# A graph layer on one core: the macro's sums one cycle later, and the copies' issue shared by two engines

### What does this kernel compute?

```python
edge_index = jnp.stack([src, dst])
h = jnp.maximum(_layernorm(x, axis=-1), 0.0)
row, col = edge_index[0], edge_index[1]
msg = jnp.concatenate([h[col], edge_attr_64], axis=1)
msg = jnp.maximum(msg @ W1a + b1a, 0.0) @ W1b + b1b
summed = jax.ops.segment_sum(msg, row, num_segments=6250)
counts = jax.ops.segment_sum(jnp.ones((200000,)), row, num_segments=6250)
agg = summed / jnp.maximum(counts, 1.0)[:, None]
hh = jnp.concatenate([h, agg], axis=1)
return x + (jnp.maximum(hh @ W2a + b2a, 0.0) @ W2b + b2b)
```

### Which lines change?

`BEHIND` is 7 where it was 6: the sums of group n run in cycle n + 7, and the first cycles, which all have a sparse group, are seven as well. The special order of a macro's opening cycle is dropped on VectorE and on TensorE: each group's local numbers and its first half of one-hots are now computed at the end of the cycle before its sums. Copies of quarters 0 and 1 are issued by the sync engine (260 of the 540), those of quarters 2 and 3 by ScalarE. In a macro's first cycle, from the third macro on, both wait until the sums of that cycle are done, since the copies overwrite what these read. One line clears `staged` in a branch that is not taken with these inputs.

```diff
--- before.py
+++ after.py
@@ -59,10 +59,11 @@
 FIRST_POWER = (127 + 60) * POWER_STEP
 SHIFT = 1.5 * 2.0 ** 23
 
-FIRST = (1,) * MACRO
-LAST = tuple(int(k < SPARSE - DENSE) for k in range(MACRO))
+BEHIND = MACRO + 1
+FIRST = (1,) * BEHIND
+LAST = tuple(int(k < SPARSE - DENSE) for k in range(BEHIND))
 EVEN = SPARSE - sum(FIRST) - sum(LAST)
-BODY = tuple((t + 1) * EVEN // (DENSE - MACRO) - t * EVEN // (DENSE - MACRO) for t in range(DENSE - MACRO))
+BODY = tuple((t + 1) * EVEN // (DENSE - BEHIND) - t * EVEN // (DENSE - BEHIND) for t in range(DENSE - BEHIND))
 CHOSEN = 7
 TURNS = 5
 TURN_G = DENSE // TURNS
@@ -125,6 +126,9 @@
     return moves
 
 
+SYNC_MOVES = (0, 1)
+
+
 def landed_copies(g, slot):
 
     return 16 * sum(len(skews(k)) for k in range(slot, g, 2))
@@ -179,7 +183,7 @@
 
     s = Count(0)
     for t, n in enumerate(FIRST + BODY + LAST):
-        cycle(s, n, Count(t), t < DENSE, t >= MACRO)
+        cycle(s, n, Count(t), t < DENSE, t >= BEHIND)
         s = s.plus(n)
 
 
@@ -576,11 +580,24 @@
                 refill(S, Count(0))
                 refill(DN, Count(0))
 
+                def skew(t):
+
+                    sp.wait_ge(routed_ready, done(t.times(len(FILLS), len(FILLS))))
+                    if t.base % MACRO == 0 and t.base >= 2 * MACRO:
+                        sp.wait_ge(summing, done(BUCKETS * (t.base - MACRO)))
+                    for q, first, last, to in skews(t.base):
+                        if q in SYNC_MOVES:
+                            lanes = slice(q * PLACES, (q + 1) * PLACES)
+                            sp.dma_start(routed[lanes, t.base // MACRO % 2, to:to + last - first, :, :].rearrange("p x b c -> p (x b c)"),
+                                         staged[t.mod(2)][lanes, first * BLOCKS:last * BLOCKS, :].rearrange("p x c -> p (x c)")
+                                         ).then_inc(skewed[t.mod(2)], 16)
+
                 def cycle(s, n, t, routes, sums_too):
                     if n:
                         refill(S, s.plus(1))
                     if routes:
                         refill(DN, t.plus(1))
+                        skew(t)
 
                 cycles(cycle)
 
@@ -979,7 +996,11 @@
                     def skew(t):
 
                         act.wait_ge(routed_ready, done(t.times(len(FILLS), len(FILLS))))
+                        if t.base % MACRO == 0 and t.base >= 2 * MACRO:
+                            act.wait_ge(summing, done(BUCKETS * (t.base - MACRO)))
                         for q, first, last, to in skews(t.base):
+                            if q in SYNC_MOVES:
+                                continue
                             lanes = slice(q * PLACES, (q + 1) * PLACES)
                             act.dma_start(routed[lanes, t.base // MACRO % 2, to:to + last - first, :, :].rearrange("p x b c -> p (x b c)"),
                                           staged[t.mod(2)][lanes, first * BLOCKS:last * BLOCKS, :].rearrange("p x c -> p (x c)")
@@ -1363,9 +1384,8 @@
                             add_bias()
                         if t.base in spill_steps:
                             spill_steps[t.base]()
-                        now = t.plus(-MACRO)
-                        opens = now.base % MACRO == 0
-                        if sums_too and not opens:
+                        now = t.plus(-BEHIND)
+                        if sums_too:
                             nodes(now, 1)
                         if n and s.base:
                             pick_first(s)
@@ -1376,13 +1396,8 @@
                             split_rows(s.plus(1))
                         if routes and following(DN, t, 2):
                             hot(DN, t.plus(2))
-                        if sums_too and opens:
-                            locals_of(now)
-                            nodes(now, 0)
                         if routes and following(DN, t) and on_vector(DN, t.plus(1)):
                             split_dense(t.plus(1))
-                        if sums_too and opens:
-                            nodes(now, 1)
                         if t.base == 9:
                             spill_same(0)
                         if t.base == 12:
@@ -1391,7 +1406,7 @@
                             add_sums(now, 0)
                         if routes and following(DN, t):
                             slots(t.plus(1))
-                        if sums_too and now.base % MACRO < MACRO - 1:
+                        if -1 <= now.base < DENSE - 1:
                             locals_of(now.plus(1))
                             nodes(now.plus(1), 0)
                         if t.base == 8:
@@ -1493,7 +1508,7 @@
                         if ahead and on_vector(DN, t.plus(1)):
                             split_dense(t.plus(1))
                         if sums_too:
-                            dve.wait_ge(summing, done(t.times(BUCKETS, BUCKETS - MACRO * BUCKETS)))
+                            dve.wait_ge(summing, done(t.times(BUCKETS, BUCKETS - BEHIND * BUCKETS)))
                             dve.sem_inc(summed, PER)
 
                     step(nc.vector.memset(spill_digits[:], 0.0))
@@ -1507,6 +1522,8 @@
                     dve.wait_ge(lane_step, 13)
                     step(nc.vector.memset(oh1[:], 0.0))
                     step(nc.vector.memset(words(0, n_routed), 0.0))
+                    for slot in range(2):
+                        step(nc.vector.memset(staged[slot], 0.0))
                     step(nc.vector.memset(loop_words(first_oh2, n_oh2), 0.0))
                     powers = power_i[:].bitcast(f32).rearrange("p (a b) -> p a b", a=1).to_broadcast([P, MR * TILES[DN], 1])
                     step(nc.vector.tensor_copy(r3[DN][:, :, W:R], powers))
@@ -1784,13 +1801,11 @@
                             z(DN, t.plus(1))
                         if on_vector(DN, t):
                             pe.wait_ge(dparts_ready, done(2 * VECTOR_UP_TO[t.base] + 2))
-                        opens = sums_too and now.base % MACRO == 0
-                        early = ((), (), (), (0,), (1,), (2, 3, 4, 5)) if opens else ((0,), (1,), (2,), (3,), (4,), (5,))
                         for f in range(len(FILLS)):
                             if f in (2, 4) and ahead and not on_vector(DN, t.plus(1)):
                                 take_off(DN, t.plus(1), f // 2 - 1)
                             route(t, f)
-                            sums_of(*early[f])
+                            sums_of(f)
                         if t.base == 9:
                             spill_keys(0)
                         if t.base == 12:
```

### Where does the old version spend its time?

One profiled execution on the slowest core, in us unless ns is written; L12 is line 12 of the kernel. 1 busy time (PEld: TensorE's weight loads), 2 busy tenths in 40 slices (PEclk: granted clock), 3 DMA queues, 4 the chain that ended last, 5 costly groups with the idle time before them and its releaser, 6 DMA issues. The chain is left out here.

```text
span 1409.1 us, 63622 instructions
## 1 busy us (share of the span) xinstructions
PE 1238.7 (88%) x26084; PEld 1175.0 (83%) x26084; DVE 1255.6 (89%) x3954; ACT 644.2 (46%) x1430; POOL 1071.0 (76%) x702
## 2 busy tenths in 40 slices
PE   4566899998989889899989989999999989999767
PEld 3455798898989889898989989898898989889765
DVE  7887798998989889898989889998998989999877
ACT  6324444454545444454544545454444545444205
POOL 3978887887878787777868787887878778787634
PEclk9789999999999999999999999999999999999989
DMA  5779797897979897888979788897978989896641
GB/s 154 281 176 236 151 187 161 184 196 151 209 152 201 165 189 160 179 188 165 201 155 203 159 180 193 170 212 160 198 160 191 180 160 206 171 203 127 154 138 63
DMA packets 243296, 249.00 MB, mean 177 GB/s; under 512 B 151960, under 2 KB 192665, under 8 KB 241849
## 3 DMA queue, kind: packets, MB, share of 16 engines
q1 hardware_dynamic: 128824, 145.51, 39.2%
q0 software_dynamic: 88256, 27.10, 23.7%
q10 hardware_dynamic: 25920, 72.29, 18.3%
HBM read 140.75 MB, written 31.76 MB: 122 GB/s over the span
## 5 line engine op out<-in xcount | busy, mean ns | idle before, releaser
L727 POOL DMA_INDIRECT sums<-vv,sidx x606 | 983.2, 1622 | 276.0 <-issue 167.0
L1702 PE MATMUL rank_ps<-area,loop 128*128 128x65 bf16 x17640 | 660.7, 196 | 49.6 <-DVE loop L1258 40.0
L1702 PEld LDWEIGHTS rank_ps<-area,loop 128*128 128x128 bf16 x17640 | 632.7, 100 | 59.6 <-DVE loop L1258 48.0
L1258 DVE TENSOR_SCALAR loop<-iota,local 128x512 bf16<-128x512 int16 (+1 forms) x1440 | 447.9, 379 | 4.2
L1687 PE MATMUL rank_ps<-r_d,oh 128*128 128x196 bf16 x2880 | 374.0, 255 | 46.3 <-issue 21.5
L1687 PEld LDWEIGHTS rank_ps<-r_d,oh 128*128 128x128 bf16 x2880 | 233.9, 99 | 80.1 <-issue 25.8
L1240 DVE TENSOR_SCALAR oh<-iota,rank 128x384 bf16<-128x384 int16 x960 | 257.2, 338 | 0.0
L970 ACT ACTIVATE loop<-rank_ps 128x392 bf16<-128x392 f32 x360 | 174.0, 497 | 67.7 <-PE rank_ps L1687 59.6
L970 ACT ACTIVATE staged<-rank_ps 128x392 bf16<-128x392 f32 x360 | 177.6, 496 | 40.1 <-PE rank_ps L1687 30.6
L959 ACT ACTIVATE vv<-c_ps 128x396 f32<-128x396 f32 x101 | 50.5, 500 | 318.0 <-PE c_ps L1676 271.0
L948 ACT ACTIVATE r_d<-z_ps 128x512 f32<-128x512 f32 x258 | 153.8, 596 | 92.0 <-PE z_ps L1657 53.6
(11 more groups left out here) (210 smaller groups left out, 949.4 us busy)
## 6 DMA issues: line engine op xcount, KB each, us to landing
ids_s<-ids SPq DMA_DIRECT2D x202, 192.0 KB
area<-loop ACTq DMA_DIRECT2D x240, 147.0 KB
et_d<-in_e_t SPq DMA_DIRECT2D x120, 256.0 KB
ids_d<-ids SPq DMA_DIRECT2D x120, 256.0 KB
area<-staged ACTq DMA_DIRECT2D x180, 147.0 KB
et_s<-in_e_t SPq DMA_DIRECT2D x101, 192.0 KB
sums<-vv,sidx POOLq DMA_INDIRECT x606
sums<-dense POOLq DMA_DIRECT2D x4, 1625.0 KB
```

The costliest lines, as they stand in the source:

```text
L727: nc.gpsimd.indirect_dma_start(out=sums[t][:, :], out_offset=bass.IndirectOffsetOnAxis(ap=index, axis=0), in_=rows, in_offset=None, comput ...
L1258: nc.vector.tensor_scalar(oh2[h][:, g, 0:units * P], iota[:, 0:units * P], local[:, n.mod(2), at:at + 1], None, ALU.is_equal).then_inc(nod ...
L1702: ins = nc.tensor.matmul(l2_ps[h][:, u * W:u * W + w], oh2[h][:, g % MACRO, u * P:(u + 1) * P], rows[:, PARTS[r]:PARTS[r] + w], start=g % ...
```

### What were the times without the change?

| what | before |
|---|---|
| median of three runs | 1417.38 us |
| profiled execution, its own time | 1410.96 us |
| its span | 1409.1 us |
| PE / DVE / ACT / POOL busy | 1238.7 / 1255.6 / 644.2 / 1071.0 us (88 / 89 / 46 / 76%) |
| scatters on POOL (606, six a sparse group) | 983.2 us busy, and 167.0 us of gaps put down to issue |
| local node numbers, first and last start (120 of them) | 149.0 and 1356.7 us |
| granted TensorE clock, mean | 0.95 |

### What was expected?

TensorE and VectorE were taken to share the bound in the loop body. From 1417 us, 62 came off for the opening waits and 10 went back for the extra end cycle, GpSimd and queueing: 1365 us, range 1338 to 1400 us.

### Did it help?

Change in run time: -3.6%.

The changed kernel takes 1367.39 us (median of four runs, 1357.63 to 1377.27), against 1418.62 us for the kernel before, measured beside it. The ratio is 0.9644, with a 95% interval of 0.9567 to 0.9721. All ratios here leave out one execution of the kernel before that fell in a slower state (1504.69 us, mean granted clock 0.78); the median of 1414.64 us that is given beside experiments 1 to 4 still holds it.

What follows compares the result with a forecast made beforehand.

Steps and rivals of the forecast that it cites:

- six quiet cycles: Loop body cycles in which no macro opens, about 9.8 us each; six would be 59.0 us a macro.
- the openings: VectorE's waits at a macro's first local, mid-cycle, for copies issued the cycle before; moving it saves 62 us.
- the extra cycle at the end: One more sums-only cycle after the body, about 4.4 us, partly given back by the seventh cycle at the start.
- queueing: Copies queueing with the loads; a cost inside the 10 us taken off, with no size of its own.
- The feared way to a slower kernel: Sync engine's copies queue behind loads; each body cycle stalls 0.6 us beyond gain; about 1425 us; slower by over 1% 0.06.

Runs made afterwards that it cites:

- experiments 1 to 4: Later start alone, 1365.52 us; shared issue alone, 1375.32 us; five scatters instead of six in the changed kernel, 1331.34 us, in the kernel before, 1401.74 us.

### Why was the prediction right?

**The main cause is the wait for a macro's last copies, which the later start of the sums covers.** In the kernel before, VectorE stood idle for 69.8 us in 20 waits before a macro's first local node numbers, until the copies issued at the end of the cycle before had landed. With the sums one cycle later these waits come to 1.9 us, and the time fell from 1418.62 to 1367.39 us. The later start alone, with every copy still issued by ScalarE, took 1365.52 us against 1414.64 (0.9655 of it): the same as the whole change at 0.9644, within their intervals. The forecast of 1365 us rested on this wait, and the later start is shown as the cause. It also drops the special order of work in a macro's opening cycle, and no run parts the order from the wait; with the order kept and the waits cut to 40.3 us, by giving half of the issuing to the sync engine, the kernel already gained 2.6%.

**The second part adds nothing that can be measured here, though it isn't worthless.** The forecast left open what handing half of the issuing to the sync engine brings by itself. Alone it took 1375.32 us (0.9744), with the landing waits cut from 69.8 to 40.3 us; how much of its gain is ScalarE's freed time was not parted. On top of the later start no change is seen (0.9655 and 0.9644), though the interval of the whole change, 0.9567 to 0.9721, leaves room for some 0.8% either way. With one scatter in six left out it does count: 0.9552 with the later start alone, 0.9415 with both, that is 1.4% of the kernel before.

**The gain of a macro was put too high, by two terms.** The forecast took 3.0 to 3.5 us a macro (six cycles, whose rows are summed together), 62 us for 19, with 4.2 us as the most: one macro of 63.17 us less six quiet cycles, 59.0 us. That macro was long. The 17 macros from the second to the nineteenth took 62.06 us on average in the same trace, which leaves 3.1 us over 59.0. In the trace of the changed kernel they took 60.26 us: 1.8 us gained. In that of the later start alone, a faster execution of 1370.19 us, they took 59.87: 2.2 us.

The second term is GpSimd. The forecast gave five groups of six scatters 57 us, from busy time and issue gaps, and so left GpSimd under the 59.0. But a scatter also waits for the earlier one on its table: in the stretch from 218 to 1243 us these waits were 24.2 us before, with which five groups already come to 58.2 us, and 52.9 us after. In that stretch of the kernel after, 1025 us went by for 513 scatters, 2.0 us each: 12.0 us a group, 60 us for five groups. GpSimd waited for VectorE for 3.3 us of that stretch, where it had waited 59.1 us before. It had become what binds: with five scatters a group the changed kernel fell from 0.9644 to 0.9415 of the kernel before, while the kernel before fell by only 0.9%, and a macro took 58.17 us, where the kernel before with five scatters took 61.80: 3.6 us gained. How much of that is GpSimd's own time and how much the scatters' traffic was not separated.

The Trainium skill, in "Perfetto Trace Analysis" (section "What 'DMA-bound' means"), lists among the things that a DMA-bound kernel can be bound on the engine that issues the DMAs, with a track solid with DMA slices. This trace comes near that for GpSimd: 829.3 us busy with 511 scatters of 1025 us, and 135.7 us of the rest put down to issue. The same page of the Trainium skill (section "DMA Instruction — SWDGE (GPSIMD)") says that such a slice ends when the descriptors are written and not when the data has moved. The trace agrees: the mean scatter takes 1.62 us, and 52.9 us of waiting for earlier scatters to land stand beside the slices, outside them.

**The sum came nearer than its terms, and that is in part luck.** The forecast took 62 us for the openings and gave 10 back for the extra cycle at the end, for GpSimd and for queueing, 52 us in all. In the profiled executions the body shrank by 35.4 us and the two ends together cost 1.7 us, so these two differ by only 33.7 us. The ends cost less than the 10 us given back; the price of the extra cycle by itself can't be read from them, since they also hold the last macro's opening and begin at other places of a cycle. The medians differ by 51.2 us because the profiled execution of before lies 7.7 us below its median and that of after 9.9 us above; where an execution at the median spends these 17.5 us no trace shows.

**The feared way to a slower kernel did not appear.** Copies that queue behind the sync engine's loads could have landed late or held up the loads. VectorE waited for the copies once, for 1.9 us. TensorE's waits for a dense group's edge features went from 1.6 to 5.7 us, and VectorE's for the ids from 1.9 to 3.8 us, in all the span. The price of about 1425 us that the forecast gave this way does not follow from its words: it fits a stall of 0.6 us in each of 120 cycles, 72 us, set against the gain of 62, and not a stall of 0.6 us more than the gain.

### What carries over to other kernels?

A consumer that waits in the middle of its work for a transfer issued just before can be moved behind the landing, if the buffer has room for one step more; here this alone gave as much as the later start together with a shared issue of the transfers. Read what a step costs from the mean of many, not from one: the macro that was read here was 1.1 us longer than the average, a third of the gain that was hoped for. Price what comes next with all of its waits, those on its own earlier transfers too: an engine with slack in a profile may have it only as long as another engine holds it up. Two repairs of one wait need not add up, and a part that measures as nothing can have been hidden by the next bound: lighten that bound in an experiment before dropping it.

### What was not expected of the hardware?

Scatters to the same table waited more for each other's landing once GpSimd ran nearly without pauses: 24.2 us in 32 waits became 52.9 us in 62, though the scatters themselves stayed at 1.62 us on average. With the later start alone, the copies still issued by ScalarE, it was 34.7 us in 44 waits. So the shared issue may have a part in it, though each is one execution. DMA was busy for 0.88 of that stretch before, 0.90 with the later start alone and 0.93 after.

The mean granted TensorE clock of the same stretch rose from 0.97 to 0.99 with the change. It was 0.99 with the later start alone too, and with the shared issue alone, which kept 40.3 us of the landing waits. In the kernel before it was 0.85 from 700.27 to 722.96 us, across one opening in which TensorE stood idle for 3.95 us in three gaps, and 1.00, the upper level of 2.4 GHz, in the cycle behind it, which TensorE's busy time filled. The two stretches (window, its us, busy us and instructions of PE, PEld, DVE, ACT and POOL, granted clock, DMA share, GB/s):

```profile
700.27:722.96 22.69, 18.74 (x385) 17.63 (x385) 17.73 (x59) 7.89 (x18) 17.96 (x12) 0.85 0.79 153
722.96:733.00 10.04, 10.04 (x236) 9.75 (x233) 8.83 (x33) 5.54 (x12) 4.76 (x3) 1.00 0.56 95
```
